# Slot attention: four buffers for raw rows and spread norms, loads of a group issued at its head, no key scaling in a group's first unit

## The diff under test

`raw` and `row_rstd` get four buffers, one for each quad of a group, with a semaphore each. The media of all four quads of the first group are issued in the setup block. In the rounds, the loads of a quad wait for the scaling of the same quad one group earlier, so that all are issued at the head. The 16 batches are dealt to the units 0, 3, 3, 3, 3, 4 instead of 2, 3, 3, 2, 3, 3.

```diff
-        raw = [sb(f"raw{k}", [ST, 4, 3, D]) for k in range(2)]
-        row_rstd = [sb(f"row_rstd{k}", [P, 4, 3 * ST]) for k in range(2)]
+        raw = [sb(f"raw{k}", [ST, 4, 3, D]) for k in range(4)]
+        row_rstd = [sb(f"row_rstd{k}", [P, 4, 3 * ST]) for k in range(4)]
...
                 sp.wait_ge(pad_set, 1)
-                for k in range(2):
+                for k in range(4):
                     load_media(sp, 4 * k, 0, k, first_loaded[k])
...
             for k in range(4):
-                if k >= 2:
-                    sp.wait_ge(keysT_ready, 4 * k - 4)
-                if k >= 2:
-                    load_media(sp, 4 * k, 0, k, first_loaded[k])
                 load_rows(sp, 4 * k, k)
...
+    STEPS = (0, 0, 3, 6, 9, 12, GB)
...
-        return [((g + 1) * GB + b, b) for b in range(i * GB // UG, (i + 1) * GB // UG)]
+        return [((g + 1) * GB + b, b) for b in range(STEPS[i], STEPS[i + 1])]
...
             for k in range(4):
-                sp.wait_ge(keysT_ready, g * GB + 4 * k - 4)
+                sp.wait_ge(keysT_ready, g * GB + 4 * k + 4 - GB)
                 if k == 0 and inside(g - 2, NCH):
                     sp.wait_ge(mix_ready, 2 * UG * g - 2 * UG)
                     sp.wait_ge(score_ready, 2 * UG * g - 2 * UG)
-                load_media(sp, g * GB + 4 * k, p, k, quad_loaded[k % 2])
+                load_media(sp, g * GB + 4 * k, p, k, quad_loaded[k])
                 load_rows(sp, g * GB + 4 * k, k)
...
             if b % 4 == 0:
-                pool.wait_ge(quad_loaded[b // 4 % 2], 96 * g - 48 + 48 * (b // 8))
-                pool.wait_ge(row_loaded[b // 4 % 2], 32 * g + 16 + 16 * (b // 8))
+                pool.wait_ge(quad_loaded[b // 4], 48 * g)
+                pool.wait_ge(row_loaded[b // 4], 16 * g + 16)
```

More of the change, by code:

```diff
@@ L1324, in slot_attention @@
         first_loaded = [sem(f"s_first_loaded{k}") for k in range(4)]
-        quad_loaded = [sem(f"s_quad_loaded{k}") for k in range(2)]
-        row_loaded = [sem(f"s_row_loaded{k}") for k in range(2)]
+        quad_loaded = [sem(f"s_quad_loaded{k}") for k in range(4)]
+        row_loaded = [sem(f"s_row_loaded{k}") for k in range(4)]
         keysT_ready = sem("s_keysT_ready")
@@ L1333, in load_media @@
             sp.dma_start(keysT[p][:, at, :], d["ctxT"][:, bass.ds(n, 4), :]).then_inc(signal, 16)
-            sp.dma_start(raw[k % 2][0:ST - 1, :, :, :],
+            sp.dma_start(raw[k][0:ST - 1, :, :, :],
                          media[:, 0:M - 2, :].rearrange("b (p t) d -> p b t d", t=3)).then_inc(signal, 16)
-            sp.dma_start(raw[k % 2][ST - 1:ST, :, 0:2, :], media[:, M - 2:M, :].unsqueeze(0)).then_inc(signal, 16)
+            sp.dma_start(raw[k][ST - 1:ST, :, 0:2, :], media[:, M - 2:M, :].unsqueeze(0)).then_inc(signal, 16)
         def load_rows(sp, n, k):
             rows = d["s_key_rows"][bass.ds(n, 4), :]
-            sp.dma_start(row_rstd[k % 2][:, :, :], rows.unsqueeze(0).to_broadcast([P, 4, 3 * ST])).then_inc(row_loaded[k % 2], 16)
+            sp.dma_start(row_rstd[k][:, :, :], rows.unsqueeze(0).to_broadcast([P, 4, 3 * ST])).then_inc(row_loaded[k], 16)
         def scale_keys(pool, n, p, b):
-            pool.tensor_tensor(keysT[p][:, b, :], keysT[p][:, b, :], row_rstd[b // 4 % 2][:, b % 4, :],
+            pool.tensor_tensor(keysT[p][:, b, :], keysT[p][:, b, :], row_rstd[b // 4][:, b % 4, :],
                                ALU.mult).then_inc(keysT_ready, 1)
@@ L1350, in scale_rows @@
             r = key_rstd[:, bass.ds(n, 1), :].rearrange("p b t -> p (b t)").unsqueeze(2).to_broadcast([ST, 3, D])
-            pool.tensor_tensor(keys[p][:, b, :, 0:D], raw[b // 4 % 2][:, b % 4, :, :], r, ALU.mult)
+            pool.tensor_tensor(keys[p][:, b, :, 0:D], raw[b // 4][:, b % 4, :, :], r, ALU.mult)
         sum_ready = sem("s_sum_ready")
@@ L1403, in _ @@
                 msq = key_msq[:, :, :].rearrange("p t b -> p b t")
+                for k in range(4):
+                    dve.memset(raw[k][:, :, 2, :], 0.0)
                 for k in range(2):
-                    dve.memset(raw[k][:, :, 2, :], 0.0)
                     dve.memset(keys[k][:, :, :, D:D + 1], 1.0)
@@ L1448, in first_keys @@
                     pool.wait_ge(first_loaded[b // 4], 48)
-                    pool.wait_ge(row_loaded[b // 4 % 2], 16 * (b // 8) + 16)
+                    pool.wait_ge(row_loaded[b // 4], 16)
                 scale_rows(pool, b, 0, b)
```

## The program it belongs to

```python
Pn = rmsnorm(P, input_norm_w)          # P: ctx_1024, 128 x 257 x 128
k_proj, v_proj = Pn @ Wk.T, Pn @ Wv.T
for _ in range(3):
    sn = rmsnorm(slots, slot_norm_w)
    scores = jnp.einsum('bkd,bmd->bkm', sn @ Wq.T, k_proj) * SCALE
    attn = jax.nn.softmax(scores, axis=-2)
    attn = attn / (jnp.sum(attn, axis=-1, keepdims=True) + EPS)
    updates = jnp.einsum('bkm,bmd->bkd', attn, v_proj)
    slots = gru_cell(updates, slots, ...)
```

## The kernel as it stood

| what | us |
|---|---|
| median of 3 runs (2745.2 to 2746.27) | 2745.64 |
| the profiled execution's own time | 2747.22 |
| its span | 2745.4 |
| PE busy in the whole span | 2448.5 (89%) |
| GpSimd scaling rows, L1351, 128 times | 111.8 busy, 146.3 idle before it |
| ScalarE idle before L1721 until GpSimd's L1603, in 1900 to 2360 us | 64.7, 7 times |

### Profiler output for the unedited kernel

The page is one execution under the profiler, slowest core; times in us unless marked ns, Lnnn a source line. Parts: engine busy times, 40 slices in busy tenths (PEclk is TensorE's granted clock), DMA queues, the critical chain, the costliest instruction groups (busy, mean ns, idle before and its releaser), DMA issues. The chain is left out here.

```text
span 2745.4 us, 80415 instructions
## 1 busy us (share of the span) xinstructions
PE 2448.5 (89%) x32396; PEld 1896.3 (69%) x32396; DVE 1613.4 (59%) x4013; ACT 1116.2 (41%) x2893; POOL 723.8 (26%) x1567
## 2 busy tenths in 40 slices
PE   6999999989998999999999999795677777778988
PEld 4888888863446999999999999242445555554644
DVE  2777777757885444444444443283676676665954
ACT  2787877861001222222222222303444344434565
POOL 1777777730000000000000000003444444403620
PEclk7999999999999999999999999797898898877999
DMA  2111111125000000000000001004333333200000
GB/s 78 34 32 31 32 32 31 32 73 156 1 1 11 9 9 9 9 14 9 9 13 11 9 9 37 10 1 117 95 97 93 95 95 95 73 1 8 3 9 31
DMA packets 74026, 104.04 MB, mean 38 GB/s; under 512 B 5384, under 2 KB 62992, under 8 KB 72720
## 3 DMA queue, kind: packets, MB, share of 16 engines
q1 hardware_dynamic: 73744, 99.80, 12.6%
HBM read 91.00 MB, written 8.65 MB: 36 GB/s over the span
## 5 line engine op out<-in xcount | busy, mean ns | idle before, releaser
L982 ACT COPY a_v_sb<-banks 128x512 f32<-128x512 f32 x256 | 168.9, 660 | 546.7 <-PE banks L909 546.7
L998 DVE SCALAR_TENSOR_TENSOR a_q_sb<-banks,a_ks_sb 128x512 f32<-128x512 f32 x256 | 177.0, 691 | 267.0 <-PE banks L909 267.0
L909 PE MATMUL banks<-a_xnc_sb,xT_sb 128*64 128x128 f32 x4096 | 269.6, 274 | 7.4 <-DMA a_xnc_sb<-a_xn 6.8
L909 PE MATMUL banks<-a_xnc_sb,a_wv_sb 128*64 128x128 f32 x4096 | 268.6, 273 | 0.0
L1088 POOL COPY e_share_sb<-e_weight_sb 128x32 f32<-128x32 f32 (+1 forms) x8 | 1.6, 209 | 989.0 <-SPq L1043 921.8
L952 PE MATMUL banks<-a_out_sb,a_wo_sb 64*128 64x128 f32 x4096 | 261.2, 278 | 0.9 <-DVE a_xc_sb L1019 0.9
L952 PEld LDWEIGHTS banks<-a_out_sb,a_wo_sb 64*128 64x128 f32 x4096 | 238.1, 188 | 9.2 <-DVE a_out_sb L1008 1.0
L909 PEld LDWEIGHTS banks<-a_xnc_sb,xT_sb 128*64 128x64 f32 x4096 | 233.2, 137 | 10.0 <-issue 8.3
L909 PEld LDWEIGHTS banks<-a_xnc_sb,a_wv_sb 128*64 128x64 f32 x4096 | 233.9, 137 | 0.0
L786 PE MATMUL banks<-a_xn_sb,a_wk_sb 128*64 128x512 f32 x1024 | 221.7, 596 | 2.4 <-PEq L97 2.4
L803 DVE SCALAR_TENSOR_TENSOR a_acc_sb<-banks,a_acc_sb 128x512 f32<-128x512 f32 x248 | 171.4, 691 | 41.6 <-PE banks L786 41.6
(11 more groups left out here) (292 smaller groups left out, 4977.1 us busy)
## 6 DMA issues: line engine op xcount, KB each, us to landing
s_keysT_sb<-ctxT SPq DMA_DIRECT2D x32, 516.0 KB
s_row_rstd_sb<-s_key_rows SPq DMA_DIRECT2D x32, 516.0 KB, 9.9
x_raw_sb<-ctx SPq DMA_DIRECT2D x128, 128.0 KB, 2.1
s_raw_sb<-ctx SPq DMA_DIRECT2D x32, 510.0 KB
a_wo_sb<-a_wo SPq DMA_DIRECT2D x2, 2048.0 KB, 31.7
xT_sb<-xT SPq DMA_DIRECT2D x1, 2048.0 KB, 7.9
a_wk_sb<-a_wk SPq DMA_DIRECT2D x1, 2048.0 KB, 9.3
a_x<-xT_sb SPq DMA_DIRECT2D x1, 2048.0 KB, 13.9
```

Of the source, the lines that this page charges most:

```text
L909: last = pe.matmul(bank[r * LD:(r + 1) * LD, i * LN:(i + 1) * LN], w[:, h * LD:(h + 1) * LD], xnc[k][:, r, :], start=True, stop=True)
L982: act.copy(v[:, :, g * HB:(g + 1) * HB], v_bank[g % 2][:, :].rearrange("p (h n) -> p n h", n=LN)).then_inc(v_kept, 1)
L998: dve.scalar_tensor_tensor(q[:, :, g * HB:(g + 1) * HB], q_bank[g % 2][:, :].rearrange("p (h n) -> p n h", n=LN), 0.0, sums, ALU.max, ALU. ...
```

## Forecast, written ahead of the run

No engine is full in the slot rounds: a unit is a chain of small steps, and GpSimd's wait for a quad sets the head's end. Sum: 2745.6 - 41 (heads) - 2 (start) = 2703 us, range 2694 to 2713.

## Timing with the edit

The edit saved 0.84% of the run time.

The changed kernel takes 2725.95 us in the median (2721.03 to 2726.83), beside 2745.95 us (2745.2 to 2748.17) for the kernel before: a ratio of 0.9916, 95% interval 0.990 to 0.9932, that is 23 us less by the ratio and 20 us by the medians. Forecast were 2703 us. The profiled execution took 2726.19 us, with a span of 2723.2 us.

What follows compares the result with a forecast made beforehand.

Steps and rivals of the forecast that it cites:

- the landing of the quad: At a group's head: the quad lands at about 1997.4 as before, while unit 1 inverts near 1993.4 and waits for it.
- six heads give 41 us: Groups 1 to 6: the head unit goes by without scaling, so six heads give 6 x 6.9 = 41 us.
- The three keys themselves: Unit 1 scales three keys, 1.5 us each, until 2001.9; next inversion due at 2003.5, with 1.6 us to spare.
- The setup block about 10 us longer: Setup block issues four quads of media; the full queue holds SyncE, and the block, about 10 us longer.
- a net gain of 2 us at the start: First group and setup: net gain put at 2 us, between a loss of 5 and a gain of 8.
- The quads land in order, all before their units: Quads land 7.6 us apart; the third and fourth, due near 2013 and 2020, come before their units.
- The way to a slower kernel: Four quads share DMA engines: first lands 23 us later, 14 us more in six groups, about 2830 us; slower 0.03.

## Looking back

### Why the prediction was wrong

**The main cause of what was measured.** The change is faster because GpSimd no longer waits for a transfer ahead of the inversion that ScalarE needs. Giving a group's first unit no keys to scale, and nothing else of the change, made the kernel 1.2% shorter (ratio 0.9883, 32 us). The head of a group, the interval from its first unit's norm inversion to the second's, fell in group 1 from 17.1 us to 9.3 us, with this alone as with the whole change; the six heads fell from 106.2 us to 67.3 with this alone and to 71.4 with the whole change. It was forecast so, with the landing of the quad: said 4 us after the inversion of unit 1 (the group's second unit), measured 5.4 us. The forecast sum was 2703 us, below the measured 2726 us by 23 us, because terms of it were mis-sized or missing.

**The step that failed: six heads give 41 us, with every other unit kept at its old length.** In the trace the heads gave 34.9 us, and the units after them took back 15.9 us (2.5 in units 1, 13.4 in the others), so 19 us net in place of 41. Two causes were each tried by a run, and two smaller ones stand in the trace:

- *TensorE's clock.* A unit at the full 2.4 GHz takes 9.3 us; one with a granted clock of 0.73, as a mean and in shares of 2.4 GHz, takes 12 us. Counted as time at the lower level of 1.2 GHz, the rounds before had 135 us; 63 of them lay in the heads and group 0's first unit, where TensorE waited anyway; after, the units that ran low had nothing to hide under: five of the six heads and the first unit of the last group came out at 11.5 to 14.5 us and not at 9.3. With one useless matmul a unit put into a wait of TensorE, the changed kernel fell by 1.26% (ratios 0.9916 to 0.979, 35 us) and the kernel before by 0.88% (24 us), whose six heads stayed as long as they were (106.9 us). By these times the low clock costs the changed kernel about 11 us more; in the rounds of the profiled executions the filling gave 22.2 and 15.7 us, which makes it 6.5 us more (the filled changed kernel's profiled execution was 5 us above its median). So it is a quarter to a half of what was missing. The direction was shown by leaving two matmuls of a unit out: the low clock grew from 120 to 193 us, and the kernel took 23 us longer. That edit also made TensorE's pauses longer (up to 3.9 us in place of 1.4), and which of the two lets the clock fall stays open. The Trainium skill, page "TensorE: Matmul & The Clock Gate", section "Part 1: The HAM clock gate", says that "the default state is throttled, and activity releases the throttle"; both runs agree with it.
- *VectorE beside GpSimd.* The forecast looked whether the three keys of unit 1 end in time and not at what they run beside. The late quad puts them beside the slot update, where three of VectorE's operations with two SBUF inputs took 0.83 to 0.95 us and not 0.42. So VectorE was busy 9.8 us in unit 1 of group 1, and the norm sum that the next inversion needs ended only at 2005.0 us. Over the rounds VectorE's busy time rose from 366 to 378 us; with the scalings cut to a sliver (8 of 128 and 24 of 258 columns) it was 358 us and the kernel 18 us shorter. That 12 us of VectorE's 20 are new with the change is read from the busy times; the kernel before with narrow scalings was not run, and how much of the 18 us is new is not shown. The Trainium skill, page "SBUF — State Buffer", section "SBUF: two separate sides", says that an operation of VectorE in a 2-port perf mode or with two SBUF inputs and one of GpSimd that reads SBUF hold a port pair in turn, and the loser blocks; the trace agrees, 0.42 against 0.95 us, and the operation that read a bank kept its 0.42. One operation with a single SBUF input was slowed as well, from 0.28 to 0.46 us; no run shows in which mode it ran.
- *The three keys themselves.* Forecast were 4.5 us for them and an end 1.6 us ahead of the next inversion. In group 1 the quad came 1.4 us later than said and the keys took 5.3 us, so they ended 10.7 us after unit 1's inversion, where the next was due after 10.2. In group 2 they ended after 10.7 us as well, in the other four after 7.2 to 9.8, where a whole unit at full clock takes 9.3; in all six the inversion waited last for VectorE.
- *A wait under the stall.* In the head of group 4 TensorE waited 2.2 us for nothing that the profile shows. The kernel before has the same wait (2.05 us) under its stall; after, that head takes 14.5 us and no other more than 12.0.

**The setup block about 10 us longer, and a net gain of 2 us at the start.** The mechanism was right: SyncE stuck in three small issues of 5.6 to 5.8 us each, where one did before. The size was 14.4 us, not 10, and the start as a whole gave nothing: the rounds began 9.7 us later, their first interval was 9.3 us shorter, and the second inversion came at 1933.7 us against 1933.3. With the third and fourth quads issued behind the norms again, the kernel took 2710.6 us, 15 us less. The forecast took this cost as given by the change and set it against a gain of its own, so the sum missed here by 2 us only; the early issue still costs the kernel 15 us.

**The quads land in order, all before their units.** Right but for one: the second quad of group 3, loaded in group 2, held GpSimd for 0.28 us, and no other later quad did. But four buffers weren't needed for it. The new deal of keys alone, with two buffers, took 2717.05 us; with four buffers and two quads in the setup block the kernel took 2710.6 us, and of the 6.5 us between them 5.5 us are the earlier start of the rounds.

**The way to a slower kernel**, four quads that share the engines and land together some 23 us late, did not happen: the first quad of a group was there 2.5 to 5.7 us after the inversion of unit 1.

The shares (6.5 to 11 us for the clock, up to 12 us for the collisions, 2 us at the start, of 20 to 23 us that were missing) should not be read to the microsecond: these costs overlap, and taking one away moves the others. With the scalings cut to a sliver the low clock fell into unit 1. And 3.7 us of the 22.2 us between the two profiled spans lie behind the last inversion, where the change touches nothing. No run ties them to the change, so as far as is known they were luck, and without them the miss would have been larger.

### What to carry to other kernels

When a stall goes, price the work that lay under it again: TensorE's low-clock time and neighbours that now run at the same moment were free in the stall and are not free behind it. Where TensorE is a link in a chain of short steps and not the bound, look at the granted clock of each unit, and try a useless matmul in a wait ahead of rearranging the work. Loads issued early in a block with a small, full queue can hold the whole block: issue what the block needs, and the rest behind it.

### What the runs showed of the hardware that was not expected

- The granted clock falls in units whose pauses are short. In the changed kernel TensorE waited at most 1.5 us at a time in the rounds, apart from one wait of 3.2 us in group 0 and one of 2.2 us in group 4, and units at 1.00 were still followed by units at 0.73. With one more matmul in the wait for the half_hn copy (ScalarE's copy of a product that VectorE needs) whole groups stayed at 1.00; with two matmuls fewer, and pauses of up to 3.9 us, 41 of the 47 intervals had a granted clock under 0.96 (24 in the changed kernel), and 193 of 523 us were at the low clock.
- More work was less time: 48 more matmuls of 128x512 made the changed kernel 1.26% faster.
- In the setup block of the changed kernel a quad goes out as three issues of 516, 510 and 4 KB. The 4 KB issue of the first quad took 0.72 us; that of the second, third and fourth held SyncE for 5.6 to 5.8 us each.
- The head of group 4 is the longest in every one of these kernels. Where the head stall is gone it is 2.1 to 7.3 us above the next longest (14.5 us after, 14.15 filled, 18.35 with two matmuls fewer); where the stall stands, 0.3 and 0.5 us. It is the one head at which the loop over groups jumps back. The wait of TensorE there, after:

```profile
2184.60 1.09 PE L1621 MATMUL banks<-s_keysT_sb,s_query_sb 128*32 128x258 f32 x8 [2.21 <-issue]
```

It waited 2.21 us for nothing that the profile shows (2.05 us in the kernel before, 6.07 with two matmuls fewer); that the jump is the cause is not shown, and no run took it apart.
